# FP4 feed-forward stage: tie factor in the divisor, scaling as a plain product, layer-norm sums gathered once

## The diff under test

In `quant_head` the tie factor moves from the scaling into the divisor, so that the scaling is a TENSOR_TENSOR of two inputs, and the scale itself is computed on GpSimd from the stored maximum. In `finish` the statistics go straight into a table, and the aggregation and the copy are dropped; the attention stage combines the table's even and odd halves for all 32 tiles at its start, on VectorE, ahead of GpSimd's two operations.

```diff
-TIES_DOWN = 1.0 - 2.0 ** -22
+TIES_DOWN = 1.0 + 2.0 ** -22
...
-def quant_head(nc, dve, src, groups, amax, scale, inv, val, unit):
+def quant_head(nc, dve, src, groups, amax, div, inv, val, unit):
...
-    nc.vector.tensor_scalar(scale, amax, 1.0 / 6.0, 1e-12, ALU.mult, ALU.max)
+    nc.vector.tensor_scalar(div, amax, TIES_DOWN / 6.0, 1e-12, ALU.mult, ALU.max)
     dve.drain()
-    nc.vector.reciprocal(inv, scale)
+    nc.vector.reciprocal(inv, div)
     dve.drain()
-    nc.vector.scalar_tensor_tensor(out=val, in0=src, scalar=TIES_DOWN, in1=inv.unsqueeze(2).to_broadcast([n, groups, BLK]),
-                                   op0=ALU.mult, op1=ALU.mult)
+    nc.vector.tensor_tensor(val, src, inv.unsqueeze(2).to_broadcast([n, groups, BLK]), ALU.mult)
...
                     nc.gpsimd.tensor_tensor(x_val[:], x_tmp[:], x_unit[:], ALU.subtract)
+                    nc.gpsimd.tensor_scalar(x_scale[:], x_amax[:], 1.0 / 6.0, 1e-12, ALU.mult, ALU.max)
                     pool.drain()
...
                     nc.gpsimd.tensor_tensor(h_tmp[:], h_val[:, q], h_unit[:, q], ALU.add)
+                    nc.gpsimd.tensor_scalar(h_scale[:, q], h_amax[:, q], 1.0 / 6.0, 1e-12, ALU.mult, ALU.max)
                     pool.drain()
...
                     nc.vector.tensor_tensor(row(m), ps_d[:, 0:D], row(m), ALU.add).then_inc(x2_ready, 1)
                     dve.drain()
-                    nc.vector.bn_stats(o_stats[:], row(m))
-                    dve.drain()
-                    nc.vector.bn_aggr(o_moments[:], o_stats[:])
-                    dve.drain()
-                    nc.vector.tensor_copy(k.mv[:, bass.ds(m, 1)].rearrange("p t s -> p (t s)"), o_moments[:])
+                    nc.vector.bn_stats(k.stats2[:, bass.ds(m, 1)].rearrange("p t s -> p (t s)"), row(m))
...
             def _(pool):
-                nc.gpsimd.tensor_scalar(spread[:], k.mv[:, :, 1], EPS, None, ALU.add)
+                pool.wait_ge(spread_ready, 1)
+                nc.gpsimd.tensor_scalar(spread[:], spread[:], 1.0 / D, EPS, ALU.mult, ALU.add)
                 pool.drain()
                 nc.gpsimd.tensor_tensor(k.rstd[:], spread[:], k.neghalf[:], ALU.pow).then_inc(rstd_ready, 1)
...
             def _(dve):
+                even, odd = (lambda j: k.stats2[:, :, j]), (lambda j: k.stats2[:, :, 3 + j])
+                nc.vector.tensor_tensor(between[:], even(1), odd(1), ALU.subtract)
+                nc.vector.tensor_tensor(within[:], even(2), odd(2), ALU.add)
+                nc.vector.tensor_tensor(k.mean2[:], even(1), odd(1), ALU.add)
+                dve.drain()
+                nc.vector.tensor_tensor(between[:], between[:], between[:], ALU.mult)
+                nc.vector.tensor_scalar(k.mean2[:], k.mean2[:], 0.5, None, ALU.mult)
+                dve.drain()
+                nc.vector.scalar_tensor_tensor(out=spread[:], in0=between[:], scalar=D / 4.0, in1=within[:],
+                                               op0=ALU.mult, op1=ALU.add).then_inc(spread_ready, 1)
                 nc.vector.memset(kst[KS:KM], 1.0).then_inc(consts, 1)
                 dve.wait_ge(rstd_ready, 1)
```

More of the change, by code:

```diff
@@ L73, in fp4_stretch @@
     dve.drain()
-    nc.vector.tensor_scalar(inv, inv, TIES_DOWN, None, ALU.mult)
+    nc.vector.tensor_scalar(inv, inv, 1.0 / TIES_DOWN, None, ALU.mult)
     dve.drain()
@@ L610, in stage_mix_ffn @@
         xn = sb("b_xn", [P, 2, TT, D])
-        x_amax, x_scale, x_inv = (sb("b_" + n, [P, GX]) for n in ("amax", "scale", "inv"))
+        x_amax, x_div, x_scale, x_inv = (sb("b_" + n, [P, GX]) for n in ("amax", "div", "scale", "inv"))
         x_val, x_unit, x_tmp = (sb("b_" + n, [P, GX, BLK]) for n in ("val", "unit", "tmp"))
@@ L616, in stage_mix_ffn @@
         h = sb("f_h", [P, FF])
-        h_amax, h_inv = (sb("f_" + n, [P, GH]) for n in ("amax", "inv"))
+        h_div, h_inv = (sb("f_" + n, [P, GH]) for n in ("div", "inv"))
+        h_amax = sb("f_amax", [P, 2, GH])
         h_scale = sb("f_scale", [P, 2, GH])
@@ L622, in stage_mix_ffn @@
         hqT = sb("f_hqT", [P, FCH, P])
-        o_stats = sb("f_stats", [P, 6])
-        o_moments = sb("f_moments", [P, 2])
         ps_h = psum("f_ps_h", [P, 4, 512])
@@ L795, in quant_x @@
                     after(dve, xq_ready, n)
-                    quant_head(nc, dve, groups(xn[:, p]), GX, x_amax[:], x_scale[:], x_inv[:], x_val[:], x_unit[:])
+                    quant_head(nc, dve, groups(xn[:, p]), GX, x_amax[:], x_div[:], x_inv[:], x_val[:], x_unit[:])
                     dve.drain()
@@ L808, in quant_h @@
                     after(dve, hq_ready, m - 1)
-                    quant_head(nc, dve, hgroups(h[:]), GH, h_amax[:], h_scale[:, q], h_inv[:], h_val[:, q],
+                    quant_head(nc, dve, hgroups(h[:]), GH, h_amax[:, q], h_div[:], h_inv[:], h_val[:, q],
                                h_unit[:, q]).then_inc(stretched, 1)
@@ L964, in stage_window_attention @@
         spread = sb("c_spread", [P, NT])
+        between = sb("c_between", [P, NT])
+        within = sb("c_within", [P, NT])
         cv = sb("c_cv", [P, TT, D])
@@ L987, in stage_window_attention @@
         m_view = ps_m[:, 1].bitcast(BF16)[0:3 * HH, 0:S]
-        (ld_cv, rstd_ready, q_normed, q_turned, q_hi, q_rest, q_mid, q_split, q_stored, s_done, max_done,
+        (ld_cv, spread_ready, rstd_ready, q_normed, q_turned, q_hi, q_rest, q_mid, q_split, q_stored, s_done, max_done,
          st_done, exp_done, pv_done, ot_out, to_done, o_read, x3_ready, va_ready, m_split, tm_done, tm_out, mw, consts) = (
             sem("c_" + n) for n in (
-                "ld_cv", "rstd", "q_normed", "q_turned", "q_hi", "q_rest", "q_mid", "q_split", "q_stored", "s_done", "max_done",
+                "ld_cv", "spread", "rstd", "q_normed", "q_turned", "q_hi", "q_rest", "q_mid", "q_split", "q_stored", "s_done", "max_done",
                 "st_done", "exp_done", "pv_done", "ot_out", "to_done", "o_read", "x3",
@@ L1166, in dve_norm @@
                     m = nc.vector.tensor_scalar(by_head(qn[:, t:t + 1]), k.xr[:, bass.ds(n * TT + t, 1)].rearrange("p t (c h d) -> p (t c) h d", c=CH, d=HD),
-                                                k.mv[:, bass.ds(n * TT + t, 1), 0],
+                                                k.mean2[:, bass.ds(n * TT + t, 1)],
                                                 k.rstd[:, bass.ds(n * TT + t, 1)], ALU.subtract, ALU.mult)
@@ L1906, in xattn_ffn @@
         k.xr = sb("x", [P, NT, D])
-        k.mv = sb("moments_x", [P, NT, 2])
+        k.stats2 = sb("stats_x2", [P, NT, 6])
+        k.mean2 = sb("mean_x2", [P, NT])
         k.neghalf = sb("neghalf", [P, NT])
```

## The program it belongs to

```python
def _layernorm(x, axis=-1, eps=1e-05):
    m = jnp.mean(x, axis=axis, keepdims=True)
    v = jnp.var(x, axis=axis, keepdims=True)
    return (x - m) / jnp.sqrt(v + eps)

def fp4_quant_dequant(x):                       # _MID, _GRID: FP4 (E2M1)
    xb = x.reshape(shape[:-1] + (shape[-1] // BLOCK, BLOCK))
    scale = jnp.max(jnp.abs(xb), axis=-1, keepdims=True) / 6.0
    scale = jnp.maximum(scale, jnp.float32(1e-12))
    xn = xb / scale
    idx = jnp.searchsorted(_MID, jnp.abs(xn))
    return (_GRID[idx] * jnp.sign(xn) * scale).reshape(shape)

def fp4_linear(x, w):
    return jnp.einsum('bsk,nk->bsn', fp4_quant_dequant(x), fp4_quant_dequant(w))

# first layer's feed-forward
gate = fp4_linear(x, w_gate); y = fp4_linear(x, w_up)
h = jax.nn.silu(gate) * y
return fp4_linear(h, w_down)

x = x + _L0_xattn_ref(_layernorm(x), ctx_1024, ...)
x = x + _L0_ffn_ref(_layernorm(x), ...)         # gives x2
x = x + _L1_xattn_ref(_layernorm(x), ctx_1024)  # needs mean and variance of x2
```

## Where the time went without the edit

| quantity | us |
|---|---|
| median of three runs (1444.26 to 1450.77) | 1446.03 |
| the profiled execution's own time | 1441.54 |
| its span | 1439.9 |
| FP4 stage, from the first iterations to its end | about 215 to 579 |
| of 40 us, 400 to 440: TensorE / VectorE / GpSimd busy | 37.63 / 35.31 / 24.53 |
| one iteration, from L814 at 416.42 to the same L814 at 436.85 | 20.43 |
| from the end of L816 (417.36) to the start of L803 (418.27) | 0.91 |

### Its profile

How to read it: one execution, slowest core, us unless ns; L and a number is a source line. 1 busy time by engine, 2 the same in 40 slices (tenths; PEclk the granted TensorE clock), 3 DMA queues, 4 the chain that set the end, 5 groups by cost and what they waited for, 6 DMA issues and landing times. The chain is left out here.

```text
span 1439.9 us, 24262 instructions
## 1 busy us (share of the span) xinstructions
PE 1175.5 (82%) x6422; PEld 830.9 (58%) x6423; DVE 852.6 (59%) x2033; ACT 410.6 (29%) x755; POOL 523.0 (36%) x542
## 2 busy tenths in 40 slices
PE   4888407899999988199999999997478999999960
PEld 3777204566666666055565655557476777777740
DVE  3666563888888885377677777643582222222217
ACT  1444002222222221034444444442102333332310
POOL 0555431666566655221221212110003444444420
PEclk8999758999999999579999999996558999999985
DMA  5566312110111000335545455512101111211229
GB/s 163 170 223 204 117 22 67 44 44 25 41 44 44 22 0 1 95 69 143 138 120 134 104 134 134 135 42 81 37 0 50 63 62 62 62 62 60 64 60 331
DMA packets 92149, 124.97 MB, mean 87 GB/s; under 512 B 12353, under 2 KB 73666, under 8 KB 92114
## 3 DMA queue, kind: packets, MB, share of 16 engines
q1 hardware_dynamic: 68434, 78.78, 20.8%
q0 software_dynamic: 14080, 32.92, 7.0%
q10 hardware_dynamic: 9600, 12.85, 2.9%
HBM read 86.32 MB, written 37.78 MB: 86 GB/s over the span
## 5 line engine op out<-in xcount | busy, mean ns | idle before, releaser
L1181 DVE TENSOR_REDUCE c_negmax<-c_ps_s 128x2 f32<-128x512 f32 x256 | 164.7, 684 | 59.8 <-PE c_ps_s L1277 58.1
L1788 PE MATMUL e_ps_h<-w,e_xT 128*128 x576 | 185.0, 465 | 1.5 <-ACT e_xT L1708 1.5
L1149 ACT ACTIVATE c_probs<-c_ps_t 128x1024 f32<-128x1024 f32 x128 | 131.0, 1023 | 160.5 <-PE c_ps_t L1291 160.4
L896 PE MATMUL f_ps_h<-guT,b_qT 128*128 128x352 f32 x512 | 163.3, 474 | 3.8 <-ACT b_qT L743 3.7
L1788 PEld LDWEIGHTS e_ps_h<-w,e_xT 128*128 128x128 f32 x576 | 104.8, 192 | 49.0 <-issue 3.9
L896 PEld LDWEIGHTS f_ps_h<-guT,b_qT 128*128 128x128 f32 x512 | 97.5, 195 | 58.3 <-issue 9.7
L1682 POOL DMA_INDIRECT e_x<-x3n,e_idx x72 | 69.8, 969 | 168.9 <-DVE e_idx L1748 164.0
L1304 PE MATMUL c_ps_o<-c_probs,c_va 128*32 128x256 f32 x1024 | 127.6, 386 | 0.1
L907 PE MATMUL f_ps_d<-dnT,f_hqT 128*128 128x256 f32 (+1 forms) x384 | 97.3, 396 | 19.1 <-DVE x L814 17.2
L1748 DVE COPY e_idx<-token 128x1 int32 (+1 forms) x72 | 10.9, 153 | 171.5 <-PE e_ps_x L1777 171.2
L1289 PE MATMUL c_ps_t<-c_qst,c_kst 99*128 99x256 bf16 x512 | 93.5, 276 | 16.9 <-DMA c_qst<-c_mT 10.2
(11 more groups left out here) (282 smaller groups left out, 2141.1 us busy)
## 6 DMA issues: line engine op xcount, KB each, us to landing
o_y<-expert_out SPq DMA_DIRECT2D x32, 256.0 KB, 4.7
k_parts<-a_kp POOLq DMA_DIRECT2D x16, 384.0 KB, 3.0
c_kst<-k_parts SPq DMA_DIRECT2D x32, 192.0 KB
q_parts<-c_qp SPq DMA_DIRECT2D x16, 384.0 KB, 10.0
c_qst<-q_parts SPq DMA_DIRECT2D x32, 192.0 KB
w<-in_L_ffn_w_dram ACTq DMA_DIRECT2D x8, 704.0 KB, 7.3
a_x<-in_x_dram SPq DMA_DIRECT2D x16, 256.0 KB, 3.9
a_ctx<-in_ctx_dram SPq DMA_DIRECT2D x16, 256.0 KB, 4.6
```

Source lines behind the costliest of these rows:

```text
L896: a = nc.tensor.matmul(ps_h[:, q, 0:HALF], qT[:, p, t, c], k.guT[:, c, q * HALF:(q + 1) * HALF], start=(c == 0), stop=(c == CH - 1))
L1149: nc.scalar.activation(probs[:, g % 2], ps_t[:].rearrange("p h (t s) -> p h t s", t=TT), ACT.Exp).then_inc(exp_done, 1)
L1181: nc.vector.tensor_reduce(negmax[:, h], ps_s[:, j].rearrange("p (t s) -> p t s", t=TT), X, ALU.max, negate=True).then_inc(max_done, 1)
L1788: m = nc.tensor.matmul(ps_h[:, p, q, 0:EF], xT[:, p, c], w1[:, bass.ds(off + (c * 2 * EF + q * EF), EF)], start=(c == 0), stop=(c == CH - 1))
```

## Timing with the edit

Slower: a run takes 1.1% more time than it did.

The changed kernel takes 1460.88 us (median; 1459.32 to 1468.38), the kernel before 1445.14 us beside it. The ratio is 1.0114, with a 95% interval of 1.0080 to 1.0149: slower by 1.1%, about 16 us. The span of the profiled execution is 1458.2 us against 1439.9.

The account below looks back on a forecast made before the run. No engine alone bounds the FP4 stage: VectorE runs almost without pause and waits on GpSimd. Some 0.8 us over about 14 iterations gives 11 us; with head, end and kinder locks, 8 us in all: 1454 us, between 1439 and 1464.

Parts of the forecast that it names:

- VectorE and GpSimd hold each other up: FP4 stage: several VectorE operations stand still until a GpSimd operation ends; turning the scaling into a plain product frees nothing.
- Of the 0.9 us that `finish` gives up, little is left: After `finish`, L585 would come 0.85 us earlier but is held until GpSimd's L703 ends, so little gain remains.
- GpSimd's scaling operations add about 0.7 us per iteration, at two places: FP4 stage: scalings estimated at 0.35 us each delay the x product and the next tile's product, about 0.7 us together.
- The reciprocal power on GpSimd meets a product and adds 0.2 us: FP4 iteration: the reciprocal power now meets VectorE's product, adding 0.2 us.
- The 0.1 us that the prediction took off: One of two shortened `finish` tails stands before a product waiting for TensorE anyway; it yields some 0.1 us per iteration.
- the sum of 0.8 us: Net loss per FP4 iteration: 0.7 us of additions plus 0.2 for the power, less 0.1, some 0.8 us.
- Fourteen iterations make 11 us: FP4 stage: about 14 steady iterations at some 0.8 us each lose 11 us.
- kinder orders take some back: Some locks between the engines may fall more kindly, so the total loss is taken as 8 us.
- The sums cost 1 us at the head of the next stage and 0.5 us are saved at the end of this one: Attention head gains three dependent small steps, about 1 us; the prediction's 0.5 us is taken off at the stage's end.
- The strongest other way: VectorE, 1.8 us shorter per iteration, slips through GpSimd gaps, keeping about 0.9 us; kernel near 1432 us; chance of faster 0.18.

## Looking back

### Why the prediction was right, and where its sum missed

The main cause of the 1.1%: the three small scaling operations that the change puts on GpSimd, 0.32 to 0.37 us each, delay GpSimd operations that VectorE has to wait for in the feed-forward (FP4) stage. With these operations alone taken out of the changed kernel it took 1438.88 us (0.9970 of the kernel before, where the change stands at 1.0114), and one iteration of the FP4 stage fell from 21.34 to 20.02 us; before it was 20.52. With the FP4 part of the change alone (tie factor in the divisor, plain product, scaling on GpSimd) the kernel took 1461.19 us, with the sums part alone (statistics gathered into a table) 1439.36.

The prediction forecast 1454 us, slower, in a range of 1439 to 1464. Step by step:

- *VectorE and GpSimd hold each other up, and a plain product with two SBUF inputs is held like the three-operand one, so that it frees nothing.* Right. In two kernels that differ by the form of the product alone, an iteration took 20.02 us (plain) and 20.01 us, and the products had the same mean of 1133 ns per hidden tile. The Trainium skill, "SBUF — State Buffer", section "Who interferes with whom", says that a VectorE instruction with two SBUF inputs contends with a GpSimd instruction that reads SBUF; the trace agrees, with a plain product of 1.72 us that ended 0.74 us after the GpSimd operation, where an undisturbed one took 0.89 us.
- *Of the 0.9 us that `finish` gives up, little is left, since VectorE comes to a GpSimd operation that still runs.* Right for the changed kernel: the small operation that makes the divisor (L585) took 1.11 us in place of 0.21 and ended at 5.82 us after the `finish` addition, before at 5.83. The saving was worth 0.10 us per iteration there at most. Without the scaling operations half of it is kept: the sums part alone shortens an iteration by 0.51 us.
- *GpSimd's scaling operations add about 0.7 us per iteration, at two places.* Right. Averaged over ten iterations, the product for x ended 14.62 us after the `finish` addition, before 14.27, and the next tile's product 20.12 us after it, before 19.37: 0.35 us at the one place, 0.40 at the other. The products do not end with the GpSimd operation, as the prediction put it, but 0.54 and 0.74 us behind it; they move with it. Counted on top of the kernel without them, all three operations bring 1.32 us: 0.34 by the one for x alone, 0.81 by the two for the hidden tiles alone, the rest together. The first of the hidden tiles' two is paid by the gain in `finish`, which leaves 0.82 us over the kernel before, or 0.72 in the ten iterations in which TensorE kept its full clock, beside a forecast of 0.8.
- *The reciprocal power on GpSimd meets a product and adds 0.2 us.* Wrong. The power ran from 412.22 to 412.94 us, the product began at 412.50 and took its undisturbed 0.89 us. The 0.1 us that the prediction took off, for the other of the two shortened tails, did not count either: the product behind it came 0.15 us earlier, but the product for x was held until the same GpSimd operation ended. That the sum of 0.8 us still came so near 0.72 is in part luck, as these two terms nearly cancel.
- *Fourteen iterations make 11 us, and kinder orders take some back: 8 us in all.* This is the step that set the number, and it was too small: the median rose by 15.7 us. In the changed kernel nothing was taken back: ten iterations at full clock brought 7.2 us. What the sum left out came on top. One iteration brought 1.8 us, 1.1 more than each of the ten: ahead of it TensorE's clock had fallen to its lower level, 1.2 GHz, for some 3 us, after a wait of 2.34 us for VectorE, and VectorE then waited 2.35 us for TensorE. The first and last iterations of the stage brought 6.3 us (3.9 up to the first of the eleven, 2.4 behind the last), of which the prediction counted some 2.4 us, three iterations at 0.8. Part of the 6.3 us is not the scaling operations' own work: the mean granted clock in these two stretches was 0.87 and 0.93, before 0.91 and 0.97, and the first stretch took 80.3 us even without the scaling operations, before 79.7 (with them 83.5). How the 6.3 us divide was not measured.
- *The sums cost 1 us at the head of the next stage and 0.5 us are saved at the end of this one.* Right: 10.46 us became 11.07.
- *The strongest other way, VectorE slipping through the gaps of GpSimd,* did not come about in the changed kernel, but it exists. With each scaling operation issued twice the kernel took 1459.00 us, no more than with one, since VectorE then came first at two places, once by 0.03 us. In these runs it is therefore not a sum of durations alone that sets the iteration, but also which engine comes first at each meeting; durations added nearly as a sum (0.34 and 0.81 of 1.32 us) only as long as that order stood.

That VectorE is held by GpSimd is read from operations that lengthen and move together in the time lines of the eight kernels; the port itself was not measured by itself. What the operations would cost at another place in GpSimd's program, ahead of its waits for VectorE, was not tried.

### What to carry to other kernels

Where VectorE and GpSimd work side by side on SBUF, moving a small operation from one to the other is not free because the receiver has room (GpSimd was busy 24.5 of 40 us in this stage): ask which operation of the other engine waits behind it. Time taken off VectorE is worth something only if it does not arrive at a GpSimd operation that is still running. And a value that is already there (the divisor differs from the scale by one part in four million) can save the operation that would recompute it: multiplying by the divisor in place of the scale took the changed kernel from 1.0114 to 0.9970 of the kernel before, with results that differ in the last bits.

### What the runs showed of the hardware that was not expected

Not every GpSimd operation holds VectorE for as long as its row says. The power on 128x2 elements shows 0.72 us, and a product with two SBUF inputs that began 0.28 us into it took 0.89 us, the undisturbed time, in the changed kernel and in the one with the FP4 part alone. VectorE's products with two SBUF inputs, and L585, did not end before the GpSimd operation of 512 or 704 elements per partition under which they began. But such an operation does not hold everything: the product L803, which reads one input from PSUM, took its usual 0.87 us inside a GpSimd operation of 1.67 us, and the reduction L583 its usual 0.68. The Trainium skill, "SBUF — State Buffer", section "SBUF: two separate sides", lets whichever of the two instructions starts first keep the shared ports until it ends; for the small power and its 0.72 us the measurement says otherwise.

More delay on one engine can cost nothing. Twice as many scaling operations, some 1.0 us more GpSimd work per iteration, left the iteration at 21.25 us, against 21.34 with half as many, as the order at two meetings turned round.
